# Attention scores in pairs of PSUM banks, with running maxima read from the SBUF copy

## The edit

Both halves of a step's scores now lie in one pair of adjacent banks, with two such pairs in turn for scores and turned maxima. One ScalarE operation copies the pair (1024 columns) and waits for the scores alone. One VectorE operation takes the running maximum of both halves, from the copy in the ring and the old maximum, both in SBUF. Turned maxima are reduced in one operation. Projections and column sums share a fifth bank.

```diff
+            def pair_of(*unit):
+                first = 2 * (pair_at[unit] % 2)
+                return ps[:, first:first + 2, :]
...
+                    def pair_bank(*unit):
+
+                        i = pair_at[unit]
+                        if i >= 2:
+                            kind, k = pair_order[i - 2]
                             if kind == "score":
-                                e.wait_ge(copied, 2 * k + o[0] + 1)
...
+                                e.wait_ge(copied, k + 1)
+                            else:
+                                e.wait_ge(max_split, 2 * k + 2)
+                        return pair_of(*unit)
+
+                    def spare_bank(*unit):
+
+                        i = spare_at[unit]
+                        if i:
+                            kind, k = spare_order[i - 1]
+                            if kind == "project":
                                 e.wait_ge(abs_copied, 2 * k + 2)
                             else:
                                 e.wait_ge(sums_copied, k + 1)
-                        return ps[:, i % BANKS, :]
+                        return ps[:, SPARE, :]
...
-                        for o in range(2):
-                            if j == 1:
-                                e.wait_ge(copied, 2 * (n - 1) + o + 1)
-                                if k:
-                                    e.wait_ge(turned, 2 * k)
-                                before = ring[:, PLACE[n - 1], o, :]
-                            else:
-                                e.wait_ge(maxed, max_count(n - 1, o))
-                                before = top[:, o, :]
-                            e.wait_ge(scored, 2 * n + o + 1)
-                            v.tensor_tensor(top[:, o, :], ps[:, bank_of("score", n, o), :], before, ALU.max).then_inc(maxed, 1)
+                        if j == 1:
+                            if k:
+                                e.wait_ge(turned, k)
+                            before = ring[:, PLACE[n - 1], :, :]
+                        else:
+                            e.wait_ge(maxed, later_keys[n] - 1)
+                            before = top[:, :, :]
+                        e.wait_ge(copied, n + 1)
+                        v.tensor_tensor(top[:, :, :], ring[:, PLACE[n], :, :], before, ALU.max).then_inc(maxed, 1)
...
+                        v.reduce_max(maxima, both.rearrange("p o (i j) -> p (o i) j", i=GH), AX.X).then_inc(max_reduced, 1)
...
-                        for o in range(2):
-                            if j == 0:
-                                e.wait_ge(scored, 2 * n + o + 1)
-                            else:
-                                e.wait_ge(maxed, max_count(n, o))
-                            e.activation(ring[:, PLACE[n], o, :], ps[:, bank_of("score", n, o), :], ACT.Copy).then_inc(copied, 1)
+                        e.wait_ge(scored, n + 1)
+                        e.activation(ring[:, PLACE[n], :, :], pair_of("score", n), ACT.Copy).then_inc(copied, 1)
```

## The program it belongs to

```python
q = concat([q_nope, rope(q_pe)])          # 16 heads, 128 + 64
k = concat([k_nope, rope(k_rope_shared)])
scores = einsum('bqhd,bkhd->bhqk', q, k) * scale
scores = where(causal, scores, -inf)
probs = softmax(scores)
out = einsum('bhqk,bkhv->bqhv', probs, v) @ wo.T
```

## Baseline

| | |
|---|---|
| median of 3 runs | 1226.47 us (1225.41 to 1226.91) |
| profiled execution, its own time | 1227.4 us |
| span of the profile | 1225.6 us |
| PE (TensorE matmul) busy | 1063.8 us, 87% |
| DVE (VectorE) busy | 857.7 us, 70% |
| POOL (GpSimd) busy | 842.6 us, 69% |
| ACT (ScalarE) busy | 770.2 us, 63% |

### Profiler output for the unedited kernel

How to read it: one execution, slowest core, us unless ns; L and a number is a source line. 1 busy time by engine, 2 the same in 40 slices (tenths; PEclk the granted TensorE clock), 3 DMA queues, 4 the chain that set the end, 5 groups by cost and what they waited for, 6 DMA issues and landing times. The chain is left out here.

```text
span 1225.6 us, 16664 instructions
## 1 busy us (share of the span) xinstructions
PE 1063.8 (87%) x5504; PEld 686.8 (56%) x5504; DVE 857.7 (70%) x1341; ACT 770.2 (63%) x1220; POOL 842.6 (69%) x453
## 2 busy tenths in 40 slices
PE   5764998899977998889889979999898897699998
PEld 5653755455544554555455545555455553588887
DVE  5663797868675887687878958888777788263443
ACT  2343777667665687577777857887676677253432
POOL 2504397979696879697997978999878886623400
PEclk9877999989997999899999989999899898889999
DMA  9431010201120212021101011111241114230000
GB/s 294 158 107 53 14 44 27 70 13 48 31 66 1 62 35 61 1 61 41 50 19 46 26 38 33 46 38 48 76 147 29 41 33 149 83 125 18 18 10 26
DMA packets 80693, 70.11 MB, mean 57 GB/s; under 512 B 22208, under 2 KB 69056, under 8 KB 80352
## 3 DMA queue, kind: packets, MB, share of 16 engines
q1 hardware_dynamic: 79104, 67.08, 18.1%
q10 hardware_dynamic: 1120, 1.84, 0.4%
q0 software_dynamic: 384, 0.14, 0.1%
HBM read 41.23 MB, written 15.20 MB: 46 GB/s over the span
## 5 line engine op out<-in xcount | busy, mean ns | idle before, releaser
L1479 POOL TENSOR_TENSOR acc<-acc,ring 128x1024 f32<-128x1024 f32 x210 | 502.0, 2391 | 75.5 <-ACT ring L1395 58.1
L1395 ACT ACTIVATE ring<-ring 128x1024 f32<-128x1024 f32 x272 | 288.0, 1060 | 104.7 <-DVE ring L1293 102.9
L1390 ACT ACTIVATE ring<-ps 128x512 f32<-128x512 f32 x544 | 301.2, 595 | 71.4 <-DVE top L1309 45.2
L1293 DVE TENSOR_TENSOR ring<-ring,ps 128x1024 f32<-128x1024 f32 x272 | 326.6, 1209 | 18.8 <-PE ps L1223 16.5
L1309 DVE TENSOR_TENSOR top<-ps,top 128x512 f32<-128x512 f32 x420 | 279.5, 688 | 72.8 <-PE ps L1196 54.9
L1196 PE MATMUL ps<-QH,k_hi 128*128 128x512 f32 x544 | 249.3, 458 | 68.8 <-POOL QL L1461 42.2
L1233 PE MATMUL ps<-ring,KN 128*64 128x512 f32 x1088 | 279.9, 634 | 9.3 <-ACT Osb L1401 7.0
L1196 PEld LDWEIGHTS ps<-QH,k_hi 128*128 128x128 f32 x544 | 106.1, 195 | 204.3 <-ACT ring L1390 73.2
L1196 PE MATMUL ps<-QL,k_hi 128*128 128x512 f32 x544 | 220.3, 405 | 0.0
L1196 PE MATMUL ps<-QH,k_lo 128*128 128x512 f32 x544 | 219.7, 404 | 0.0
L1233 PEld LDWEIGHTS ps<-ring,KN 128*64 128x64 f32 x1088 | 67.8, 142 | 128.6 <-issue 102.6
(11 more groups left out here) (179 smaller groups left out, 1256.0 us busy)
## 6 DMA issues: line engine op xcount, KB each, us to landing
XW<-XS SPq DMA_DIRECT2D x256, 32.0 KB, 1.8
RB<-r_scratch SPq DMA_DIRECT2D x64, 128.0 KB, 2.9
o_scratch<-Osb SPq DMA_DIRECT2D x32, 256.0 KB, 2.2
outputs_first<-o_scratch SPq DMA_DIRECT2D x16, 512.0 KB, 7.0
X<-in_L_attn_x_dram SPq DMA_DIRECT2D x8, 512.0 KB, 9.2
QS<-qt_scratch SPq DMA_DIRECT2D x16, 256.0 KB, 3.1
RT<-in_rope_q_dram SPq DMA_DIRECT2D x16, 256.0 KB, 3.2
RC<-RC SPq DMA_DIRECT2D x64, 64.0 KB, 2.0
```

Of the source, the lines that this page charges most:

```text
L1293: v.tensor_tensor(piece, piece, ps[:, MB:MB + 2, :], ALU.subtract).then_inc(shifted, 1)
L1390: e.activation(ring[:, PLACE[n], o, :], ps[:, bank_of("score", n, o), :], ACT.Copy).then_inc(copied, 1)
L1395: e.activation(piece, piece, ACT.Exp, scale=SCALE).then_inc(probs_ready, 1)
L1479: e.tensor_tensor(a, before, ring[:, PLACE[m], :, :], ALU.add).then_inc(probs_summed, 1)
```

## Forecast, written ahead of the run

GpSimd with VectorE's maxima was to become the limit: 240 maxima of 1.09 us add 262 us over some 870 us of steps, which at 96% filling lengthens the stretch by about 160 us, to 1388 us (range 1335 to 1440).

## Timing with the edit

Change in run time: +51.1%.

| | before | after |
|---|---|---|
| median | 1226.69 us (4 runs) | 1853.1 us (4 runs, 1850.9 to 1853.25) |
| ratio | | 1.511 (95% interval 1.507 to 1.515) |
| span of the profile | 1225.6 us | 1851.2 us |

What follows compares the result with a forecast made beforehand.

Steps and rivals of the forecast that it cites:

- no longer waits for the maximum: ScalarE's copy in the attention: freed from waiting for VectorE's maximum, counted as a help by busy time, no size given.
- The sum by busy time: GpSimd in the attention: mean 83 plus 30 us in each 100, 118 at 96% filling, stretch about 160 us longer.
- the 1.09 us: GpSimd's cost for each VectorE maximum read from SBUF, taken from trace rows; 240 of them make 262 us.
- The port: VectorE maxima with two SBUF inputs and GpSimd take turns; a maximum itself waits for up to 2.39 us.
- The forecast of 160 us: Growth of the attention stretch, from GpSimd's 100 us becoming 118 us at 96% filling.
- The other side: Attention: maxima fall mostly into GpSimd's idle gaps, shorter copy chain removes TensorE's waits; about 1205 us, chance of faster 0.04.

## Looking back

### Why the prediction was wrong: the copy closed a round trip between two engines

**The main cause.** The maximum of a step used to wait for TensorE's scores; after the change it waits for ScalarE's copy of them. In most slots (a slot is one step's turn in the programs of the engines) ScalarE works the exponential of an older step first, and that waits for VectorE's subtraction; VectorE works the maximum ahead of the next subtraction. So a slot became one chain, subtraction, exponential, copy, maximum, and then the next slot's subtraction, two engines taking turns with hardly any overlap. VectorE stood idle for 482 us behind ScalarE's copies, and ScalarE for 660 us behind the subtractions. Of the 626 us that the change cost, 344 come from the maximum standing behind the copy: a kernel with the change, whose maxima read PSUM but waited for the copy, took 1630.3 us, and with the maximum ahead of the copy instead it took 1286.3 us (in both TensorE fills a pair of banks again only after copy and maximum). Of these 344 us, 272 went away by putting the copy ahead of the exponentials in ScalarE's program (1358.5 us), with no change in any operation's size or operands; the same chain then closes over two slots instead of one. The rest of the 626 us is 223 us for turns that VectorE and GpSimd take at SBUF and 60 us for the pairing, both below.

**The step that failed.** The prediction held that the copy "no longer waits for the maximum" and put this down as a gain. That half was read; the other half, that the maximum now waits for the copy, was left out, and the chain that this closed, worth 344 us, stood nowhere in its sum. It was a turned arrow, not a removed one, and it had to be followed through the order of each engine's program: what stands in front of the copy on ScalarE, and what does that wait for? The rows for it were there beforehand, in the page of the kernel before: exponentials, copies (two in a step) and subtractions.

```profile
L1395 ACT ACTIVATE ring<-ring 128x1024 f32<-128x1024 f32 x272 | 288.0, 1060 | 104.7 <-DVE ring L1293 102.9
L1390 ACT ACTIVATE ring<-ps 128x512 f32<-128x512 f32 x544 | 301.2, 595 | 71.4 <-DVE top L1309 45.2
L1293 DVE TENSOR_TENSOR ring<-ring,ps 128x1024 f32<-128x1024 f32 x272 | 326.6, 1209 | 18.8 <-PE ps L1223 16.5
```

Subtraction 1.21 us, exponential 1.06 us, two copies of 0.6 us and two maxima of 0.69 us are in all some 4.8 us one after the other, against a slot of about (1021.3 - 112.9) / 272 = 3.3 us, from the start of the first maximum to that of the last. A chain longer than the slot, closed on itself, sets the pace whatever the engines' shares are. In the changed kernel a slot took (1646.4 - 118.4) / 272 = 5.6 us.

**The sum by busy time.** The forecast added to GpSimd's work 1.09 us for each maximum, 262 us in all, and took GpSimd with the maxima for the new limit. That is the right sum where a full engine sets the pace. In the changed kernel GpSimd was busy for 54 to 57 us of each 100 in two stretches of the attention, where it had been busy for 80 to 86 before; nothing was full. The term was too large for GpSimd's share too: its busy time rose from 842.6 to 926.5 us, by 84 us, since most of the waiting fell to the maxima. The rows behind the 1.09 us had shown less as well: a sum of 3.12 us in place of 2.39, which is 0.73 us more. A sum of busy times gives a bound from below, and it says nothing of a chain.

**The port.** That a VectorE operation with two SBUF inputs and a GpSimd operation that reads SBUF take turns, at what is called the port here, was right. In the changed kernel a maximum that began at 809.13, while a sum ran until 810.69, ended at 811.77, 1.08 us after the sum. The Trainium skill (SBUF — State Buffer, section "Who interferes with whom") describes such turns: "Whoever issues first gets the shared pair for the whole instruction; the other **fully blocks** (not throttle)", there of VectorE's two-port modes, and it lists operations with two SBUF inputs as contending with GpSimd's reads. The trace agrees for the second kind: the maxima averaged 2207 ns with both inputs in SBUF and 1225 ns with one in PSUM. The forecast of 160 us for it lies between the two differences that were measured, but that is partly luck, since it was priced as the growth of a full GpSimd, which no run showed. With the round trip in place the port cost 223 us, as reading the new scores from PSUM behind the copy took the kernel from 1853.1 to 1630.3 us. There each wait for the port lengthens the chain: about (2207 - 1225) ns for each of the 210 maxima after a job's first, or 206 us. With the copy ahead of the exponentials it cost 133 us (1492.0 us with the maxima from SBUF, 1358.5 us with the new scores from PSUM). In both differences the kernel that reads PSUM also has TensorE wait for the maximum, so each is the least that the port cost.

**The other side.** The way in which the time might have fallen, shorter copies freeing TensorE's banks, didn't come about. In the changed kernel TensorE's idle time in front of the first product of each half of scores grew from 68.8 us, 42.2 of them behind GpSimd, to 262.1 us, 223.4 of them behind the copies. The operations did get cheaper: the copy of a step took 1.01 us in place of 2 x 0.60 us, and a maximum from PSUM 1.22 us in place of 2 x 0.69 us. But with the maximum read from PSUM ahead of the copy, which leaves the pairs and the shared bank in place, the kernel still took 1286.3 us against 1226.6 us for the kernel before on the same chip, 1.048 times as long (1.046 to 1.051). So pairing, the two pairs and the shared bank together cost about 60 us net. Which of them does it stays open. One candidate, argued only, is that a maximum of both halves must wait for the second half's scores, and the copy of both for the whole maximum: ScalarE stood idle for 149.1 us behind maxima there, against 45.2 us in the kernel before.

### What to carry to other kernels

When a change moves an operation's input to another engine's output, write down the new wait and then follow it through each engine's program order until it comes back: if it closes within one slot, add up the durations on it and compare that with the slot. Idle time in which engine A waits for B and B for A, with no engine full, is how such a loop looks in the profile, and reordering one engine's instructions may break it. And price two-input SBUF operations on VectorE next to a busy GpSimd from any pair of them that the trace already has.

### What the runs showed of the hardware

A VectorE maximum of 128x1024 took the same time from SBUF and SBUF, when nothing held it up, as from PSUM and SBUF: 1224 ns the shortest in the changed kernel, and a median of 1225 ns where only the new scores came from PSUM instead. The extra time of two SBUF inputs lay in waiting for GpSimd: each of the 199 maxima of the changed kernel that took over 1.3 us ended 1.08 to 1.09 us after a GpSimd operation that had been under way when it began. With one input in PSUM all 240 took 1224 to 1227 ns, and 203 of them began while a GpSimd operation was under way.

Who pays depends on who comes second. In the changed kernel it was mostly the maxima (2207 ns, the sums 2373 ns), and some of GpSimd's other operations, such as the two kinds on the queries, which went from 1281 to 1684 ns and from 1285 to 1823 ns. With the copy put ahead of the exponentials both maxima and sums paid (1821 ns and 2745 ns).
